# Moving matmul groups of a gated delta-rule stage: state products, decay rows, k1 taps and the turn of the gated output

## The edit

On TensorE, for each tile:

- `state` (t > 0) comes ahead of the four k0 taps instead of behind them;
- `decay` comes behind `turn_squares` instead of ahead of it (at t = 0 and ahead of the loop it moves to the start of `decayed`);
- the first two k1 taps come ahead of both `from_state` groups instead of between them;
- `turn_y` comes between the two first v0 taps, behind all products and query chunks, instead of ahead of the second group of products.

ScalarE copies y.0 and y.1 at the end of the tile, and the order of the ring follows; VectorE scales z behind the fourth product instead of behind the first half of k. The work itself stays as it is.

```diff
--- before.py
+++ after.py
@@ -745,10 +745,10 @@
         return names + ["ks.0", "ks.1", "qs.0", "qs.1"] * state + DVE_D
 
     QP = [f"qp.{i}" for i in range(PAIRS // 2)]
-    TAIL = ["y.0", "y.1"]
-    ACT_D = ["ex.0", "ex.1", "k.0", "k.1"] + QP[0:2] + TAIL + QP[2:]
+    ACT_D = ["ex.0", "ex.1", "k.0", "k.1"] + QP + ["y.0", "y.1"]
     DVE_D = [f"kq.{i}" for i in range(4)] + ["out"]
     KK = ["k0", "k1"]
+    TAIL = ["y.0", "y.1"]
 
     with ExitStack() as ctx:
         def sb(name, shape, dt=F32):
@@ -1004,6 +1004,9 @@
             def decayed(b, t):
 
                 src = shifted[t % TPB]
+                if t <= 0:
+                    decay(b, t, 0)
+                    decay(b, t, 1)
                 pe.wait_ge(k_ready.sem, k_ready.at(b, t + 2))
                 turn_heads(b, k2, "k")
                 done = 2 if t > 0 else 0
@@ -1012,11 +1015,12 @@
                 products(b, 0)
                 query_chunks(b, 0)
                 query_chunks(b, 1)
-                turn_y(b, t)
                 products(b, 1)
                 query_chunks(b, 2)
                 query_chunks(b, 3)
-                taps(b, shifted[1 - t % 2], "v0", 0, 2)
+                taps(b, shifted[1 - t % 2], "v0", 0, 1)
+                turn_y(b, t)
+                taps(b, shifted[1 - t % 2], "v0", 1, 1)
                 project_out(b, t)
 
             def level_zero(b, t, g):
@@ -1150,8 +1154,6 @@
             pe.wait_ge(actb.done.sem, actb.done.at(0, 2 + len(QP)))
             taps(0, shifted[1], "k0", 0, 4)
             query_squares(0, 0)
-            decay(0, -1, 0)
-            decay(0, -1, 1)
             turn_squares(0, -1)
             decayed(0, -1)
             pe.wait_ge(none_before, 1)
@@ -1184,10 +1186,10 @@
                             if l == 4:
                                 gate_tap(b, f"z{G}", 0 if G == 1 else None)
                         if l == LEVELS - 1:
+                            if t > 0:
+                                state(b, t)
                             actb.was_done(pe, b, t, "h")
                             taps(b, shifted[t % 2], "k0", 0, 4)
-                            if t > 0:
-                                state(b, t)
                         for G in range(2):
                             if l < LEVELS - 1:
                                 join_t(b, t, l, G)
@@ -1199,12 +1201,12 @@
                             turn_h(b, t + 2, "h")
                             gate_tap(b, "z1", 1)
                     query_squares(b, t + 1)
-                    decay(b, t, 0)
-                    decay(b, t, 1)
                     turn_squares(b, t)
                     if t > 0:
+                        decay(b, t, 0)
+                        decay(b, t, 1)
+                        taps(b, shifted[t % 2], "k1", 0, 2)
                         from_state(b, t, 0, "ks")
-                        taps(b, shifted[t % 2], "k1", 0, 2)
                         from_state(b, t, 1, "qs")
                     decayed(b, t)
             b, t = turns - 1, U
@@ -1312,12 +1314,12 @@
                 tanh_of(b, "k1")
                 query_rows(b, 0)
                 query_rows(b, 1)
-                evacuate(b, "y.0", yT[:, 0:4, :])
-                evacuate(b, "y.1", yT[:, 4:8, :])
                 to_bf16(0)
                 query_rows(b, 2)
                 query_rows(b, 3)
                 to_bf16(1)
+                evacuate(b, "y.0", yT[:, 0:4, :])
+                evacuate(b, "y.1", yT[:, 4:8, :])
 
             def right_side(b, t):
 
@@ -1573,7 +1575,6 @@
                 if t != U - 2:
                     dve.wait_ge(*kd_of(b, t + 1))
                 silu(b, "k0", k2)
-                scale_z(b, t)
 
                 def product(i):
                     hb, two = divmod(i, 2)
@@ -1590,6 +1591,7 @@
                 silu(b, "k1", k2)
                 product(2)
                 product(3)
+                scale_z(b, t)
                 add_out(b, t)
 
             def correct(b, t, step, half):
```

## What the kernel has to compute

```python
def _L0_attn_ref(x, W_in, W_ba, conv_w, dt_bias, A_log, norm_w, W_o):
    H, HD = (16, 64)
    qkvz = x @ W_in
    q, k, v, z = jnp.split(qkvz, 4, axis=-1)
    ...
    qkv = jax.lax.conv_general_dilated(qkv, conv_w, ...)     # causal, 4 taps per channel
    qkv = jax.nn.silu(qkv).transpose(0, 2, 1)
    ...
    q = _l2norm(q) * HD ** (-0.5)
    k = _l2norm(k)
    def step(S, inp):
        qt, kt, vt, gt, bt = inp
        S = S * jnp.exp(gt)[..., None, None]
        pred = jnp.einsum('bhk,bhkv->bhv', kt, S)
        S = S + jnp.einsum('bhk,bhv->bhkv', kt, (vt - pred) * bt[..., None])
        o = jnp.einsum('bhk,bhkv->bhv', qt, S)
        return (S, o)
    ...
    y = y * jax.lax.rsqrt(jnp.mean(y * y, axis=-1, keepdims=True) + 1e-06)
    y = norm_w * y * jax.nn.silu(z)
    return y.reshape(Bb, Tt, KV) @ W_o
```

## Where the time went without the edit

| | |
|---|---|
| time, median of 3 | 6153.27 us (6147.44 to 6153.87) |
| time of the profiled execution | 6153.87 us |
| span of the profile | 6152.0 us |
| busy: PE, DVE, ACT, POOL | 5258.3 us (85%), 3563.2 (58%), 2997.8 (49%), 2703.0 (44%) |
| from a tile to the next, first product with the state at 2010.97 and at 2064.23 us | 53.3 us |
| two k1 taps between the two products with the state (x4 matmuls in the trace) | 1.98 us |
| scaling of z on VectorE | 1.22 us |
| turn of y on TensorE, then its two copies on ScalarE | 1.04 us, 1.09 us |

### Profiler output for the unedited kernel

The page is one execution under the profiler, slowest core; times in us unless marked ns, Lnnn a source line. Parts: engine busy times, 40 slices in busy tenths (PEclk is TensorE's granted clock), DMA queues, the critical chain, the costliest instruction groups (busy, mean ns, idle before and its releaser), DMA issues. The chain is left out here.

```text
span 6152.0 us, 209614 instructions
## 1 busy us (share of the span) xinstructions
PE 5258.3 (85%) x79535; PEld 3957.2 (64%) x79536; DVE 3563.2 (58%) x6981; ACT 2997.8 (49%) x6002; POOL 2703.0 (44%) x3041
## 2 busy tenths in 40 slices
PE   4999999999999999999999965778888799995596
PEld 3666666666666666666666644656666566664496
DVE  6566666666666666666666655444444666665444
ACT  1555555555555555555555521523333355452175
POOL 5665565666666665665666632510000200004553
PEclk9999999999999999999999988989999899996598
DMA  3000000000000000000000012200000000001124
GB/s 110 20 24 21 24 24 24 24 24 24 24 24 22 23 24 20 24 24 24 24 24 24 24 35 49 76 14 0 0 0 0 3 0 0 0 0 48 40 69 129
DMA packets 126313, 167.56 MB, mean 27 GB/s; under 512 B 33016, under 2 KB 110880, under 8 KB 123052
## 3 DMA queue, kind: packets, MB, share of 16 engines
q1 hardware_dynamic: 94924, 123.07, 6.7%
q0 software_dynamic: 14080, 26.64, 1.3%
q10 hardware_dynamic: 16640, 8.39, 0.7%
HBM read 118.84 MB, written 105.69 MB: 36 GB/s over the span
## 5 line engine op out<-in xcount | busy, mean ns | idle before, releaser
L924 PE MATMUL bank<-wc,shifted 128*128 128x512 f32 (+1 forms) x2344 | 1040.7, 563 | 48.3 <-DVE z L1525 28.1
L1336 ACT ACTIVATE TT<-bank 128x512 bf16<-128x512 f32 x640 | 374.1, 595 | 536.3 <-PE bank L1075 269.7
L924 PEld LDWEIGHTS bank<-wc,shifted 128*128 128x128 f32 x2344 | 397.4, 191 | 325.0 <-issue 281.0
L1425 POOL TENSOR_TENSOR qa<-qa,qt 128x512 f32<-128x512 f32 x390 | 487.2, 1270 | 34.9 <-POOL qt L1420 34.9
L1093 PE MATMUL bank<-X,kqe 64*64 64x64 f32 x12480 | 448.0, 221 | 42.3 <-DVE rb L1600 19.7
L1420 POOL TENSOR_TENSOR qt<-qp,cq 128x256 f32<-128x256 f32 x780 | 459.4, 620 | 23.2 <-POOL qa L1425 23.2
L1093 PEld LDWEIGHTS bank<-X,kqe 64*64 64x64 f32 x12480 | 400.1, 134 | 89.0 <-issue 79.0
L1645 DVE TENSOR_TENSOR yb<-bank,masks 128x512 bf16<-128x512 f32 x512 | 351.6, 687 | 136.2 <-PE bank L1046 136.2
L3286 DVE TENSOR_REDUCE mxp_full<-bank_full 128x2 f32<-128x512 f32 x524 | 325.5, 684 | 111.7 <-PE bank_full L3035 111.7
L1336 ACT ACTIVATE T<-bank 128x512 bf16<-128x512 f32 x512 | 287.4, 596 | 137.9 <-PE bank L1057 135.9
L1797 POOL IOTA ids_l1m<- 128x128 int32 x1 | 0.2, 244 | 761.9 <-ACTq L146 761.9
(11 more groups left out here) (549 smaller groups left out, 13087.2 us busy)
## 6 DMA issues: line engine op xcount, KB each, us to landing
sent_l0f<-blank_l0f SPq DMA_DIRECT2D x64, 528.0 KB
sent_l1m<-blank_l1m SPq DMA_DIRECT2D x64, 528.0 KB
xin<-sent_l1m SPq DMA_DIRECT2D x139, 66.0 KB, 1.8
taken_l1m<-back_l1m SPq DMA_DIRECT2D x16, 512.0 KB, 8.7
xin<-sent_l0f SPq DMA_DIRECT2D x75, 66.0 KB, 1.9
x_sb<-in_L_attn_x_dram SPq DMA_DIRECT2D x32, 128.0 KB, 2.9
cw_stage<-in_L_attn_conv_w_dram SPq DMA_DIRECT2D x4, 1024.0 KB, 6.8
x_rows<-x_sb ACTq DMA_DIRECT2D x8, 512.0 KB, 11.7
```

The costliest lines, as they stand in the source:

```text
L924: mm = pe.matmul(bk[:, cols], src[:, j, :], w["wc"][:, j, at * 512 + cols.start:at * 512 + cols.stop], start=(j == 0), stop=(j == TAPS - 1 ...
L1336: nc.scalar.activation(dst, bk[:, :].rearrange("p (h a u) -> p h a u", h=8, u=1 << l), ACT.Copy).then_inc(actb.done.sem, 1)
L1425: ins = pool.tensor_tensor(qa[:, H, :], qa[:, H, :], qt[:, H, :], ALU.add)
```

## Timing with the edit

Change in run time: +5.5%.

| | before | after |
|---|---|---|
| time, median | 6153.57 us (6147.44 to 6170.18, 4 runs) | 6490.74 us (6478.59 to 6524.32, 4 runs) |
| ratio, 95% interval | | 1.0546 (1.0519 to 1.0574) |
| profiled execution, and its span | 6153.87 us, 6152.0 us | 6522.39 us, 6520.6 us |
| from the first tile to the 64th | 3323.3 us | 3645.4 us |
| shortest tile with t = 1 or 2 | 53.21 us | 58.41 us |

A forecast was written before the change was run, and what follows sets the result against it. TensorE was taken to bound the changed stage, 64 tiles of about 53.3 us. Adding 4.6 us in 48 tiles and 2.5 in 16 gave 261 us; with a little off for slack, 6395 us, 8 times in 10 between 6300 and 6460.

The forecast's parts named there:

- TensorE has no slack, so what it waits in a tile adds to the time: The changed stage: TensorE bounds it, 64 tiles of about 53.3 us, idle gaps mostly below half a microsecond.
- State products ahead of the k0 taps, +1.0 us in a tile with a state: TensorE, t > 0: waiting for both VectorE banks adds 1.2 us; taps hide the 0.22 us wait for S, so +1.0.
- Decay and k1 taps moved, +1.1 us: TensorE, t > 0: 0.85 us wait goes, turn_squares loses cover (+0.4), qs products wait for both banks (+1.5); together +1.1.
- The move of y, +2.5 us in every tile: Tile's end: output projection starts 2.9 us later behind scaling, conversion and copies; second products come earlier but wait; about +2.5.
- The same +2.5 us in the 16 tiles with t = 0: Tiles with t = 0: of the whole change only the move of y costs there, +2.5 us each.
- Sum 261 us, less 19 for slack: Whole kernel: +4.6 us in 48 tiles and +2.5 in 16, 261 us; a little taken off for unseen slack.
- Nothing but waits was added up: The forecast's sum: it adds up delays of TensorE from waits for other engines, 261 us over 64 tiles.
- The other way it could go: all new waits covered, 6102 us: TensorE: new waits all covered, old waits of 0.22 and 0.85 us vanish in 48 tiles, 6102 us; faster given 0.04.

## Afterwards

### Why the prediction had the sign right and the size too small

The prediction said 6395 us, 6300 to 6460; measured were 6490.74 us. So the direction held, and the time lies 31 us above the range. The growth was 337 us where 242 had been forecast.

**Main cause.** The move of the gated output y (its scaling on VectorE behind the last key products, its turn on TensorE behind them too, its copies on ScalarE behind the second conversion to bfloat16) carries most of the loss. Done alone on the kernel before, it took 6436.98 us, 277 us more. In each tile TensorE waits 1.87 us ahead of the output projection for ScalarE's copies, which stand behind a conversion that itself waits for GpSimd. With nothing but the copies moved ahead of that conversion, the changed kernel took 6373.47 us, 117 us less, and the wait was gone without one coming in its place.

Step by step ("steady tile" is the shortest tile with t = 1 or 2, in which a state exists; tiles with t = 0 have none):

- *TensorE has no slack, so what it waits in a tile adds to the time.* Right. The steady tile grew from 53.21 to 58.41 us, by 5.20 us, and the three parts of the change, each measured alone, add up to 5.22.
- *State products ahead of the k0 taps, +1.0 us in a tile with a state.* Right in kind: alone it made 0.78 us a tile, and the kernel took 6217.37 us against 6159.44. The products need both of VectorE's PSUM banks, so they wait 1.73 us for its last eviction; the taps had needed one bank that was free earlier.
- *Decay and k1 taps moved, +1.1 us.* Right: alone 1.10 us a tile, and 6204.89 us. The k1 taps had filled the time in which VectorE empties the two banks between the two groups of products with the state; without them TensorE waits 1.59 us there.
- *The move of y, +2.5 us in every tile.* This term was too small. The order of the chain was right (copies of y behind the conversion), but in the 48 tiles with a state it measured 3.34 us, 40 us more in all. The term left out is a collision: GpSimd's first instruction for the second half of the unit diagonal took 1.42 us where it had taken 0.66, since VectorE now scaled z at the same time. With the scaling alone put back early in the changed kernel, it took 0.66 us, the steady tile became 0.77 us shorter, and the time fell by 26 us. The prediction had taken the 3.1 us from the last eviction to the end of the conversion over from the old trace, where VectorE was idle at that point; they became 3.85.
- *The same +2.5 us in the 16 tiles with t = 0.* It measured 2.38 us, and that is luck. The prediction had no rows for these tiles. The collision is in them too (1.42 us), and what offset it was a gain that the prediction did not have: in the kernel before, the early scaling waited there for GpSimd's factors and held up the first eviction of key products, 2.66 us after the products began and 1.16 in the changed kernel. When the scaling alone was put back early, these tiles became 0.73 us longer.
- *Sum 261 us, less 19 for slack.* The steady tiles make 48 x 5.20 + 16 x 2.36 = 287 us. The 19 us taken off for unseen slack had no row behind them; none was found.
- *Nothing but waits was added up.* This put a term at nothing that was there. Behind the longest of the new waits TensorE's granted clock falls to the lower level, 1.2 GHz, for a while, and the matmuls behind the wait take longer: the projection took 3.52 us and not 2.05. None of 63 tiles before shows this, 18 of the changed kernel do; there the lower level lasted 61 us in all, which can cost at most half of that. Of the three parts measured alone, it showed where a wait of 1.73 us (18 tiles) or 1.87 us (46 tiles) had come, and not where the longest new wait was 1.61 us. With the move of y alone, taking away the wait of 1.87 us brought the count from 46 to 12 and the time down by 183 us, of which 123 are the wait itself. Most of the other 60 us is the clock: TensorE was busy 72 us less for the same matmuls.
- *The other way it could go: all new waits covered, 6102 us.* The old waits of 0.22 and 0.85 us did go, but the new ones were not covered: one tile of the changed kernel shows 1.73, 0.45, 1.61, 0.36, 0.62 and 1.87 us.

The Trainium skill, on "SBUF — State Buffer" (section "SBUF: two separate sides"), says that VectorE and GpSimd share a pair of ports to SBUF under an exclusive lock, which a VectorE operation with two SBUF inputs and a GpSimd operation that reads SBUF contend for: whichever starts first has it for its whole instruction. The trace agrees for this pair: the scaling of z, which has two inputs in SBUF, ran from 2141.44 to 2142.66, and the GpSimd instruction began at 2141.75 and lasted until 2143.17, 0.51 us behind the end of the scaling, where alone it takes 0.66 in all. It does not show the same the other way round: in the same tile VectorE combined two SBUF tensors of 128x1024 in 1.22 us, from 2132.25, although a GpSimd instruction on SBUF ran from 2131.05 to 2133.98 by the profile, whose spans on GpSimd are rough.

The 95 us between the forecast growth of 242 us and the measured 337 are then: 26 of the steady tiles (287 against 261: 40 of the move of y, less what the other terms had too high), 19 of the deduction, 35 between the first and last tile for half clock and the loop edge together (322 against 287), and 15 that the profiled tiles do not hold (337 by the medians against 322 in one execution). No single one of them makes the miss.

What stays open: why 46 tiles fall to half clock with the move of y alone and only 18 with the whole change, although the wait of 1.87 us is in both; and why the wait at the edge of the loop, which the profile puts down to nothing but issue, went from a median of 1.12 us to 1.90 (15 edges, some 12 us). It comes with the move of y: the edge waited 1.86 us in the kernel with that move and the copies early, and 1.00 and 1.16 us with only the state products, or only decay and k1 taps, moved. What in the move lengthens it was not isolated.

### What to carry to other kernels

On an engine without slack, price a reordering by what each moved piece used to hide: independent matmuls between a group that fills two banks and the next that needs both hide the time of two evictions (here a wait of 1.6 us, and 1.1 us a tile in the end). Follow the chain across all engines to its end, and look at what runs beside each link at its new place: a VectorE operation on two SBUF tensors moved onto a GpSimd instruction more than doubled the latter (0.66 to 1.42 us). Where a new wait of about the length of the ones here that cost clock (1.72 us and more; 1.61 did not) appears on TensorE, add the clock to the bill and not only the wait. Look at each kind of tile by itself, as the tiles with t = 0 had waits of their own, and don't take off time for slack that no row shows.

### What the runs showed of the hardware

- TensorE's granted clock left full speed in a stage that had it throughout. All 138 stretches at half clock in the tiles of the six kernels that have them began at the end of a wait of 1.72 to 2.19 us or right behind it; the two kernels whose waits stayed at 1.61 us or less have none. It did so in a part of the tiles only: 43 times behind the 63 projection waits of 1.87 us with the move of y alone. Taking those waits away gave back about 60 us beyond the waits themselves. The Trainium skill, on "TensorE: Matmul & The Clock Gate" (section "What's actually happening"), says "the default state is throttled, and activity releases the throttle"; the granted clock of 0.98 over that kernel's tiles, against 1.00 with the wait taken out, agrees.
- A GpSimd select over 128x512 in float32 took 1.42 us beside a VectorE multiplication of two SBUF tensors, and 0.66 us without it, in all 64 tiles each way.
